# Fewer state turns, more adding DMAs, moved x transposes and a row-tiled last down in a layer kernel (selective scan plus mixture of experts)

## Chip, cores and metric

One core of one Trainium2 chip runs the whole program. The metric is the device time of one launch in microseconds, as the median of several runs. Times inside the program come from one profiled execution.

## What is computed

The input x has 2 batches of 512 tokens of width 256. The output is x + attention part + feed-forward part, both of the layer-normed x. Cut to what matters:

```python
xn = _layernorm(x)
# selective scan, 16 states per channel
x_dbl = jnp.einsum('bld,kd->blk', xn, W_xproj)           # 64 for delta, 16 B, 16 C
delta = jax.nn.softplus(jnp.einsum('blr,dr->bld', delta, W_dt) + b_dt)
deltaA = jnp.exp(delta[..., None] * A)
BX = delta[..., None] * Bmat[:, :, None, :] * x[..., None]
h = dA * h + bx                                          # over 512 tokens
y = jnp.einsum('bdn,bn->bd', h, c)                       # sum over the 16 states
y = y + D * x
# feed-forward: 8 experts of 176 units (top 2 by softmax), and 704 shared units
moe_out = jnp.einsum('te,eth->th', C, expert_out)        # expert: silu(x@wg) * (x@wu) @ wd
shared = jax.nn.sigmoid(x @ Wsg) * swiglu(x, Sg, Su, Sd)
out = x + y + moe_out + shared
```

## The kernel before

The feed-forward part is dense: the 2,112 units of all experts and of the shared part are cut into 17 chunks m (16 of 128 units, the last of 64), and each chunk is done for both batches b. `FFN` lists these 34 pairs (m, b); its index is k, the step of the main loop. The first 7 chunks are done for batch 0 (k = 0 to 6), then for batch 1 (k = 7 to 13), the others for both in turn. Per k: PE projects up and gate (`project`, L915: 6 matmuls each, high and low parts of the operands), ACT takes tanh or silu of the gate, DVE weighs up by the router's gates (`qs`, L775) and combines (`ag`, L789, or `hid`, L797), POOL or DVE multiplies to `hid` (L403), and PE adds `hid` times the down weights into the PSUM accumulator of the batch (`down`, L977), one step of k later.

The scan has 2 x 16 states s; state s is done in step k = s + 2 (`LEAD`), on 2 x 128 channels as partitions and 512 tokens as columns. `bb` and `cc` are B and C rows of the state, loaded by SP from DRAM and spread over the partitions, three buffers each. POOL multiplies u = delta times x by `bb` (`drive`, L389, state s + 1 in the step of state s), ACT makes the decay exp(delta A) in PSUM (L570), DVE scans (L748, two per state) and weighs with `cc` (`weigh_h`, L759) into `hc`, which has six slots. The sum over the states is not made by an engine: POOL issues a DMA that adds slot s - 2 onto slot s (`add_link`, L411), so even and odd states form two chains. Where a chain ends, PE turns the slot into the accumulator with eight 128x128 transposes (`turn_chain`, L985). Batch 0 has four such ends (states 6, 7, 14, 15), batch 1 two (27, 28), and the states 29 to 31 are turned one by one. A DMA also adds D x onto states 1 and 17 (`add_skip`, L434).

Every engine's order is written out by hand. On PE, step k is gate and up, then down(k - 1), then a turn where k - 4 is an end. The x transposes of batch 1 (`turn_x(1)`, L876) stand behind down(2) at k = 4. On POOL, step k is drive, low part of the next weights (L370), the odd DMAs (delta of batch 1 at k = 10, L423, and the skip), link(k - 2), and hidden(k). On SP, step k is the load of `bb` for state k + 1, a weight chunk when its slot is free (L288), and the load of `cc` for state k + 1; at k = 8 and 9 also the rows of batch 1 and four small loads. DVE's weigh_h of state s waits until the slot, last used by state s - 6, has been read:

```python
if s - HS in ENDS:
    dve.wait_ge(chain_done, ENDS.index(s - HS) + 1)
elif s >= HS:
    dve.wait_ge(summed[s % 2], 16 * links_upto(s - HS + 2))
```

At the end DVE makes the last hid of 64 units (`hidden_last`), PE does the last down with 64 rows, telling DVE after half of it (`down_half`), and DVE adds each half of the tokens to x (`finish`, L820), after which SP and ACT store.

Of the kernel before, what the change touches and what calls it, by code (L numbers as in the profile page):

```python
# [5 lines left out]
ALU = mybir.AluOpType  # L6
# [6 lines left out]
P = 128  # L13
NB = 2
L = 512
H = 256
KC = H // P
TB = L // P
# [32 lines left out]

DIRECT = S - 3
STARTS = [0, 1, N // 2, N // 2 + 1, N, N + 1]
LINKS = [s for s in range(DIRECT) if s not in STARTS]
ENDS = [s for s in LINKS if s + 2 in STARTS or s + 2 >= DIRECT]
HS = 6

SKIP = (1, N + 1)  # L60

# [40 lines left out]
def build(nc, x, w, wproj, wdt, alog, dskip, consts, out):  # L102
    ctx = ExitStack()
    with ctx:
# [3 lines left out]
        def sem(name):  # L108
            return ctx.enter_context(nc.semaphore(name))

        def sems(name, n):
            return [sem(f"{name}{k}") for k in range(n)]
# [104 lines left out]
        hid_ready = sem("hid_ready")  # L217
        hid_last = sem("hid_last")
        down_done = sem("down_done")
        down_half = sem("down_half")  # L220
        bx_ready = sem("bx_ready")
        dA_ready = sem("dA_ready")
        scanned = sem("scanned")
        hc_ready = sem("hc_ready")
        y_done = sem("y_done")
        summed = sems("summed", 2)
        chain_done = sem("chain_done")
        skip_ready = sem("skip_ready")
        skip_in = sem("skip_in")
# [128 lines left out]
        def _(pool):  # L358
# [46 lines left out]
            def add_link(s):  # L405
# [3 lines left out]
                if s - 2 in SKIP:  # L409
                    pool.wait_ge(skip_in, 16 * (SKIP.index(s - 2) + 1))  # L410
                pool.dma_start(hc[:, s % HS, :, :], hc[:, (s - 2) % HS, :, :], accum_op=ALU.add)\  # L411
                    .then_inc(summed[s % 2], 16)

            def add_x():
                pool.wait_ge(xl_set, 1)
                pool.wait_ge(xnT_act, NB)
                pool.dma_start(xl[:, :, tokens(1)].bitcast(F32), xnT[:, :, tokens(1)], accum_op=ALU.add)\
                    .then_inc(xl_in, 16)
# [27 lines left out]
            for k in range(1, NF - 1):  # L446
                if k == 7:
                    replicate(1)
                if k >= LEAD:
                    drive(k - LEAD + 1)  # L450
                for m in range(3, CHUNKS):
                    if (m == k + 2 if m < WS else m == FULL and k == first_k(m) - 2):
                        low_w(m)
                    elif WS <= m < FULL and 2 <= first_k(m) - k <= 3:
                        low_half(m, first_k(m) - k - 2)
                if k == 5:
                    add_x()
                if k == 10:
                    add_delta()
                if k == 13:  # L460
                    make_u()
                if k - LEAD in SKIP:
                    add_skip(SKIP.index(k - LEAD))
                if k - LEAD in LINKS:
                    add_link(k - LEAD)
                if k not in HERE:
                    hidden(k)
# [191 lines left out]
        def _(dve):  # L659
# [91 lines left out]
            def weigh_h(s, kc):  # L751
                dve.wait_ge(scanned, KC * s + kc + 1)
                if kc == 0:
                    dve.wait_ge(c_in[s % 3], 16 * (s // 3 + 1))
                    if s - HS in ENDS:
                        dve.wait_ge(chain_done, ENDS.index(s - HS) + 1)
                    elif s >= HS:
                        dve.wait_ge(summed[s % 2], 16 * links_upto(s - HS + 2))
                dve.tensor_tensor(hc[:, s % HS, kc, :], ps[:, DA + kc, :], cc[:, s % 3, :], ALU.mult)\  # L759
                   .then_inc(hc_ready, 1)  # L760
# [42 lines left out]
            def hidden_last(k):  # L803
                dve.wait_ge(ag_ready, k + 1)
                dve.wait_ge(q_ready, k + 1)
                dve.wait_ge(down_done, k - 1)
                dve.tensor_tensor(units(hid, k), units(ag, k), units(qs, k), ALU.mult).then_inc(hid_last, 1)

            def finish(b):
                dve.wait_ge(chain_done, sum(s < N * (b + 1) for s in ENDS))  # L810
                if b:
                    dve.wait_ge(y_done, S - DIRECT)
                last = max(k for k in range(NF) if FFN[k][1] == b)
                for k in range(2):
                    if last == NF - 1 and k == 0:
                        dve.wait_ge(down_half, 1)
                    else:
                        dve.wait_ge(down_done, last + 1)
                    t = slice(TB * b + 2 * k, TB * b + 2 * k + 2)
                    dve.tensor_tensor(xt[:, t, :], xt[:, t, :], acc(b)[:, 2 * k:2 * k + 2, :], ALU.add)\  # L820
                       .then_inc(y_final, 1)
# [41 lines left out]
        def _(pe):  # L863
# [95 lines left out]
            def down(k):  # L959
                m, b = FFN[k]  # L960
                first = m == 0
                if first:
                    pe.wait_ge(delta_ready, KC)
                    if b:
                        pe.wait_ge(z_out, KC)
                pe.wait_ge(w_in[m % WS], 16 * (m // WS + 1))
                if k in HERE:
                    pe.wait_ge(ag_ready, k + 1)
                elif k < NF - 1:
                    pe.wait_ge(hid_ready, hidden_by(k))  # L970
                else:
                    pe.wait_ge(hid_last, 1)
                rows_used = P if whole(k) else HALF
                for j in range(TB):
                    if k == NF - 1 and j == 2:
                        last.then_inc(down_half, 1)
                    last = pe.matmul(acc(b)[:, j, :], units(hid, k)[:, j * P:(j + 1) * P],  # L977
                                     w_r[0:rows_used, m % WS, 2 * KC * P:],
                                     start=first and j % 2 == 0, stop=True, skip_group_check=True)
                last.then_inc(down_done, 1)  # L980

            def turn(s, kc):
# [4 lines left out]
                return last  # L987

            def turn_chain(s):
                pe.wait_ge(summed[s % 2], 16 * links_upto(s))  # L990
                for kc in range(KC):
                    last = turn(s, kc)
                last.then_inc(chain_done, 1)
# [26 lines left out]
            turn_gates(0)  # L1020
            gated(1)
            for k in range(2, 5):
                up(k)
                gated(k)
                down(k - 2)
            turn_x(1)
            down(3)
            for k in range(5, NF):
                if k in SILU:
                    gated(k)  # L1030
                up(k)
                if whole(k) and k not in SILU:
                    gated(k)
                if k == 6:
                    turn_small(1)
                if k == 7:
                    turn_gates(1)
                    full_rank(1, 0)
                if k == NF - 1:
                    turn_y(S - 2)  # L1040
                down(k - 1)
                if k - 2 - LEAD in ENDS:
                    turn_chain(k - 2 - LEAD)
                if k - LEAD in (DIRECT, S - 1):
                    turn_y(k - LEAD)
                if k == 5:
                    project_x(1)
                if k == 7:
                    full_rank(1, 1)
# [56 lines left out]
```

## Time and profile before

| what | value |
|---|---|
| median of 3 runs | 191.5 us (191.38 to 191.85) |
| profiled execution, its own time | 192.26 us |
| its span, first to last instruction | 190.5 us |
| mean granted clock of TensorE | 0.998 of full speed |
| HBM read, written | 24.80 MB, 1.18 MB |
| DMA moved in all | 40.58 MB, mean 213 GB/s |

The profiled execution is one launch; its own time has 1.8 us around the span. All positions below are microseconds from the start of the span. A timeline row names an engine's idle time before an instruction in brackets, with what ended it.

### The profile page before, as it was taken

How to read it: one execution, taken by the hardware profiler on the slowest of the kernel's cores; microseconds unless marked ns; L12 is line 12 of the kernel's file. 1: busy time of each engine (PE TensorE's matmuls, PEld its weight loads, DVE VectorE, ACT ScalarE, POOL GpSimd, SP SyncE). 2: the span in 40 equal slices, each digit the busy share in tenths (PEclk: the TensorE clock that was granted, in tenths of full speed). 3: DMA queues.
4: the chain of work that ended last, by engine and by line, in shares of the span. 5: the costliest groups of instructions: out<-in, count | busy, mean ns of one | idle time of the engine just before them, and what ended most of it. 6: DMA issues, size and time to landing. Idle time of an engine off the chain costs nothing.

```text
span 190.5 us, 2730 instructions
## 1 busy us (share of the span) xinstructions
PE 179.5 (94%) x807; PEld 139.8 (73%) x807; DVE 175.1 (92%) x265; ACT 118.5 (62%) x174; POOL 154.2 (81%) x120
## 2 busy tenths in 40 slices
PE   7779796999999999998999999999999999999992
PEld 2336584886877888886887788887787777778781
DVE  1699999998699998999999999999999999999992
ACT  2289995374436695857786976767777685342310
POOL 1054799999869997899999996989998999997600
PEclk9999999999999999999999999999999999999999
DMA  6844952699987999899999995999999999893006
GB/s 170 283 159 97 342 210 110 182 225 197 192 207 140 184 247 216 260 336 283 255 201 247 285 273 162 261 233 247 252 252 257 275 280 265 210 228 78 0 0 222
DMA packets 18905, 40.58 MB, mean 213 GB/s; under 512 B 2249, under 2 KB 4618, under 8 KB 18890
## 3 DMA queue, kind: packets, MB, share of 16 engines
q1 hardware_dynamic: 14202, 25.73, 42.6%
q0 software_dynamic: 4144, 14.16, 39.1%
q10 hardware_dynamic: 544, 0.52, 0.8%
q8 instruction: 6, 0.10, 0.2%
q14 instruction: 9, 0.07, 0.1%
HBM read 24.80 MB, written 1.18 MB: 136 GB/s over the span
## 4 chain that ended last, share of the span: by engine, by line
PE 53%; DVE 21%; issue 8%; DMA 7%; ACT 5%; POOL 3%; SPq 1%; DVEq 0%; POOLq 0%; ACTq 0%
PE ps L915 28%; PE ps L977 18%; DVE ps L748 11%; PE ps L985 4%; DMA w_r<-w 4%; DVE qs L775 4%; DVE hc L759 4%; DMA hc<-hc 3%; POOL bx L389 1%; DVE ag L789 1%; POOL hid L403 1%; PE ps L896 1%; PE ps L886 1%; ACT wg_h L501 1%; ACT L595 1%
## 5 line engine op out<-in xcount | busy, mean ns | idle before, releaser
L389 POOL TENSOR_TENSOR bx<-u,bb 128x1024 f32<-128x1024 f32 x31 | 79.4, 2561 | 1.5 <-issue 1.5
L748 DVE TENSOR_TENSOR_SCAN ps<-ps,bx 128x512 f32<-128x512 f32 x64 | 74.8, 1214 | 0.4 <-POOL bx L389 0.3
L977 PE MATMUL ps<-w_r,hid 128*128 128x256 f32 (+1 forms) x272 | 64.5, 380 | 0.3 <-POOL hid L403 0.3
L915 PE MATMUL ps<-xh,wg_h 128*128 128x512 f32 x130 | 55.5, 427 | 3.6 <-DVE qs L775 2.8
L977 PEld LDWEIGHTS ps<-w_r,hid 128*128 128x128 f32 (+1 forms) x272 | 51.0, 189 | 9.5 <-issue 1.7
L915 PE MATMUL ps<-xl,wg_h 128*128 128x512 f32 x130 | 51.3, 395 | 0.0
L915 PE MATMUL ps<-xh,wg_l 128*128 128x512 f32 x130 | 51.3, 395 | 0.0
L570 ACT ACTIVATE ps<-delta,A 128x512 f32<-128x512 f32 x64 | 41.7, 684 | 3.9 <-DVE hc L759 3.8
L585 ACT ACTIVATE th<-ps 128x512 f32<-128x512 f32 (+1 forms) x25 | 14.9, 596 | 46.1 <-PE ps L915 46.1
L759 DVE TENSOR_TENSOR hc<-ps,cc 128x512 f32<-128x512 f32 x64 | 40.5, 675 | 0.0
L403 POOL TENSOR_TENSOR hid<-ag,qs 128x512 f32<-128x512 f32 (+1 forms) x22 | 30.5, 1386 | 5.1 <-DVE ag L789 2.9
L915 PEld LDWEIGHTS ps<-xh,wg_h 128*128 128x128 f32 x130 | 24.4, 188 | 13.5 <-issue 8.3
L915 PEld LDWEIGHTS ps<-xh,wg_l 128*128 128x128 f32 x130 | 24.4, 188 | 5.9
L915 PEld LDWEIGHTS ps<-xl,wg_h 128*128 128x128 f32 x130 | 24.5, 188 | 5.0 <-issue 0.5
L411 POOL DMA_DIRECT2D hc<-hc x23 | 24.1, 1047 | 1.8 <-DVE hc L759 0.9
L775 DVE TENSOR_TENSOR qs<-ps,cb 128x512 f32<-128x512 f32 x32 | 21.9, 683 | 0.3
L362 POOL TENSOR_TENSOR wg_l<-w_r,wg_h 128x512 fp32r<-128x512 f32 (+1 forms) x8 | 10.4, 1304 | 11.6 <-ACT wg_h L501 10.5
L789 DVE SCALAR_TENSOR_TENSOR ag<-th,ps 128x512 f32<-128x512 f32 (+1 forms) x23 | 15.7, 681 | 4.1 <-ACT th L585 3.9
L370 POOL TENSOR_TENSOR wg_l<-w_r,wg_h 128x256 fp32r<-128x256 f32 x18 | 16.1, 896 | 0.0
L638 ACT ACT_TABLE_LOAD x9 | 11.5, 1283 | 0.2
L617 ACT ACT_TABLE_LOAD x9 | 11.5, 1283 | 0.2
L501 ACT ACTIVATE wg_h<-w_r 128x512 fp32r<-128x512 f32 (+1 forms) x17 | 10.3, 608 | 1.6 <-DMA w_r<-w 1.6
(90 smaller groups left out, 127.4 us busy)
## 6 DMA issues: line engine op xcount, KB each, us to landing
hc<-hc POOLq DMA_DIRECT2D x23, 512.0 KB, 7.2
bb<-rows SPq DMA_DIRECT2D x32, 256.0 KB, 5.2
cc<-rows SPq DMA_DIRECT2D x32, 256.0 KB, 4.8
w_r<-w SPq DMA_DIRECT2D x17, 384.0 KB, 7.4
hc<-soft POOLq DMA_DIRECT2D x2, 512.0 KB, 5.9
out<-xt SPq DMA_DIRECT2D x3, 256.0 KB, 2.3
xt<-x SPq DMA_DIRECT2D x1, 512.0 KB, 6.9
xl<-xnT POOLq DMA_DIRECT2D x1, 512.0 KB, 6.7
```

Of the source, the lines that this page charges most:

```text
L370: pool.tensor_tensor(wg_l[:, s, c], w_r[:, s, c], wg_h[:, s, c].bitcast(F32), ALU.subtract)\
L389: pool.tensor_tensor(bx[:, s % 2, :, :], u[:, :, tokens(b)], bs[:, None, :].to_broadcast([P, KC, L]), ALU.mult).then_inc(bx_ready, KC)
L403: pool.tensor_tensor(units(hid, k), units(ag, k), units(qs, k), ALU.mult).then_inc(hid_ready, 1)
L411: pool.dma_start(hc[:, s % HS, :, :], hc[:, (s - 2) % HS, :, :], accum_op=ALU.add)\
L570: act.activation(ps[:, DA + kc, :], delta[:, kc, tokens(b)], ACT.Exp, scale=A[:, kc * N + n:kc * N + n + 1]).then_inc(dA_ready, 1)
L585: act.activation(units(th, k), gate_rows(k), ACT.Tanh, scale=0.5).then_inc(th_ready, 1)
L748: dve.tensor_tensor_scan(ps[:, DA + kc, :], ps[:, DA + kc, :], bx[:, s % 2, kc, :], 0.0, ALU.mult, ALU.add).then_inc(scanned, 1)
L759: dve.tensor_tensor(hc[:, s % HS, kc, :], ps[:, DA + kc, :], cc[:, s % 3, :], ALU.mult)\
L775: dve.tensor_tensor(units(qs, k), up_rows(k), weight, ALU.mult).then_inc(q_ready, 1)
L789: dve.scalar_tensor_tensor(units(ag, k), units(th, k), 1.0, gate_rows(k), ALU.add, ALU.mult)\
L915: last = pe.matmul(ps[:, bank, :], gate_up(wt, m, part * KC + kc), xs[:, kc, tokens(b)], start=kc == 0 and k == 0, stop=kc == KC - 1 and k ...
L977: last = pe.matmul(acc(b)[:, j, :], units(hid, k)[:, j * P:(j + 1) * P], w_r[0:rows_used, m % WS, 2 * KC * P:], start=first and j % 2 == 0 ...
```

## The change

Three edits.

1. Batch 0's states form two chains of eight instead of four of four: states 8 and 9 are linked too, a further adding DMA (`fold`, at k = 19 on POOL) puts state 14's slot onto state 15's, and PE turns one slot at k = 22 (`TURNS`) instead of four at k = 10, 11, 18 and 19. DVE's weigh_h of state 20 waits for the fold, that of state 21 for the turn.
2. `turn_x(1)` on PE stands ahead of up(4) instead of behind down(2).
3. The last down is made in two row tiles: DVE writes hid of tokens 0 to 255 to partitions 0 to 63 and of tokens 256 to 511 to partitions 64 to 127, the down weights of the 64 units lie in both halves of the partitions (`down_order`), and PE alternates matmuls between the two halves. `down_half` is gone; both adds wait for the whole.

```diff
 DIRECT = S - 3
-STARTS = [0, 1, N // 2, N // 2 + 1, N, N + 1]
+STARTS = [0, 1, N, N + 1]
 LINKS = [s for s in range(DIRECT) if s not in STARTS]
-ENDS = [s for s in LINKS if s + 2 in STARTS or s + 2 >= DIRECT]
+FOLD = N + 3
+ENDS = [N - 1, DIRECT - 2, DIRECT - 1]
 HS = 6
+TURNS = {FOLD + 3: ENDS[0], S - 1: ENDS[1], S: ENDS[2]}
...
+            def fold():
+                for s in (N - 2, N - 1):
+                    pool.wait_ge(summed[s % 2], 16 * links_upto(s))
+                pool.dma_start(hc[:, (N - 1) % HS, :, :], hc[:, (N - 2) % HS, :, :], accum_op=ALU.add)\
+                    .then_inc(folded, 16)
...
+                if k == FOLD:
+                    fold()
                 if k - LEAD in LINKS:
                     add_link(k - LEAD)
...
-                    if s - HS in ENDS:
+                    if s - HS == N - 2:
+                        dve.wait_ge(folded, 16)
+                    elif s - HS in ENDS:
                         dve.wait_ge(chain_done, ENDS.index(s - HS) + 1)
...
-                dve.tensor_tensor(units(hid, k), units(ag, k), units(qs, k), ALU.mult).then_inc(hid_last, 1)
+                for i in range(2):
+                    t = slice(i * L // 2, (i + 1) * L // 2)
+                    dve.tensor_tensor(hid[i * HALF:(i + 1) * HALF, k % 2, t], ag[0:HALF, k % 2, t], qs[0:HALF, k % 2, t],
+                                      ALU.mult).then_inc(hid_last, 1)
...
-                    if last == NF - 1 and k == 0:
-                        dve.wait_ge(down_half, 1)
-                    else:
-                        dve.wait_ge(down_done, last + 1)
+                    dve.wait_ge(down_done, last + 1)
...
+            def down_last(k, m, b):
+                pe.wait_ge(hid_last, 2)
+                for j in range(TB // 2):
+                    for i in range(2):
+                        t = TB // 2 * i + j
+                        r = slice(HALF * i, HALF * i + HALF)
+                        last = pe.matmul(acc(b)[:, t, :], hid[r, k % 2, t * P:(t + 1) * P],
+                                         w_r[r, m % WS, 2 * KC * P:], start=False, stop=True, skip_group_check=True)
                 last.then_inc(down_done, 1)
...
             def turn_chain(s):
-                pe.wait_ge(summed[s % 2], 16 * links_upto(s))
+                if s < N:
+                    pe.wait_ge(folded, 16)
+                else:
+                    pe.wait_ge(summed[s % 2], 16 * links_upto(s))
...
             for k in range(2, 5):
+                if k == 4:
+                    turn_x(1)
                 up(k)
                 gated(k)
                 down(k - 2)
-            turn_x(1)
             down(3)
...
-                if k - 2 - LEAD in ENDS:
-                    turn_chain(k - 2 - LEAD)
+                if k in TURNS:
+                    turn_chain(TURNS[k])
```

The first place is POOL from k = 10 to k = 12. `delta<-soft` is the softplus of batch 1's delta, `hc<-hc` a link, `bx<-u,bb` drive, `wg_l` a low weight part. What an instruction waits for stands in brackets. Before:

```order
L389 TENSOR_TENSOR bx<-u,bb 128x1024 [waits scanned,b_in0]
L423 DMA delta<-soft 128x2x512 [waits z_out,soft_ready]
L403 TENSOR_TENSOR hid<-ag,qs 128x512 [waits down_done,q_ready,ag_ready]
L389 TENSOR_TENSOR bx<-u,bb 128x1024 [waits scanned,b_in1]
L370 TENSOR_TENSOR wg_l<-w_r,wg_h 128x256 [waits wh_ready]
L403 TENSOR_TENSOR hid<-ag,qs 128x512 [waits down_done,q_ready,ag_ready]
L389 TENSOR_TENSOR bx<-u,bb 128x1024 [waits scanned,b_in2]
L370 TENSOR_TENSOR wg_l<-w_r,wg_h 128x256 [waits wh_ready]
L411 DMA hc<-hc 128x1024 [waits summed0,hc_ready]
```

Now:

```order
L392 TENSOR_TENSOR bx<-u,bb 128x1024 [waits scanned,b_in0]
L432 DMA delta<-soft 128x2x512 [waits z_out,soft_ready]
L414 DMA hc<-hc 128x1024 [waits summed0,hc_ready]
L406 TENSOR_TENSOR hid<-ag,qs 128x512 [waits down_done,q_ready,ag_ready]
L392 TENSOR_TENSOR bx<-u,bb 128x1024 [waits scanned,b_in1]
L373 TENSOR_TENSOR wg_l<-w_r,wg_h 128x256 [waits wh_ready]
L414 DMA hc<-hc 128x1024 [waits summed1,hc_ready]
L406 TENSOR_TENSOR hid<-ag,qs 128x512 [waits down_done,q_ready,ag_ready]
L392 TENSOR_TENSOR bx<-u,bb 128x1024 [waits scanned,b_in2]
```

Two links were put in, behind the delta DMA and a step later, and the link of k = 12 now waits for the landing of the one of k = 10 instead of that of k = 8.

The second place is POOL at k = 19, the skip of batch 1 and what follows. Before:

```order
L434 DMA hc<-soft 128x1024 [waits hc_ready,skip_ready]
L403 TENSOR_TENSOR hid<-ag,qs 128x512 [waits down_done,q_ready,ag_ready]
L389 TENSOR_TENSOR bx<-u,bb 128x1024 [waits scanned,b_in1]
L370 TENSOR_TENSOR wg_l<-w_r,wg_h 128x256 [waits wh_ready]
L411 DMA hc<-hc 128x1024 [waits summed0,hc_ready]
```

Now:

```order
L443 DMA hc<-soft 128x1024 [waits hc_ready,skip_ready]
L420 DMA hc<-hc 128x1024 [waits summed1,summed0]
L406 TENSOR_TENSOR hid<-ag,qs 128x512 [waits down_done,q_ready,ag_ready]
L392 TENSOR_TENSOR bx<-u,bb 128x1024 [waits scanned,b_in1]
L373 TENSOR_TENSOR wg_l<-w_r,wg_h 128x256 [waits wh_ready]
```

The fold stands between the skip and hidden(19), and waits for both chains.

## Rows read from the trace of the kernel before

**Rows 1.** The page: busy us of each engine, share of the span.

```profile
PE 179.5 (94%) x807; PEld 139.8 (73%) x807; DVE 175.1 (92%) x265; ACT 118.5 (62%) x174; POOL 154.2 (81%) x120
```

**Rows 2.** Chain of waits: start us, us, what; the first and last of four turns.

```profile
38.18 0.87 PE ps L876 x8
...
72.30 0.87 PE ps L985 x8
...
117.02 0.87 PE ps L985 x8
```

**Rows 3.** Timeline of PE: start us, us, instruction [idle before <-releaser].

```profile
33.40 0.47 PE L915 MATMUL ps<-xh,wg_h 128*128 128x512 f32 x1 [1.78 <-DVE qs L775]
```

**Rows 4.** Timeline of DVE at k = 5, 11, 15, 19, 21 and 23.

```profile
44.26 0.69 DVE L789 SCALAR_TENSOR_TENSOR ag<-th,ps 128x512 f32<-128x512 f32 x1 [0.93 <-ACT th L585]
...
76.64 0.69 DVE L789 SCALAR_TENSOR_TENSOR ag<-th,ps 128x512 f32<-128x512 f32 x1 [0.34 <-ACT th L585]
...
92.95 2.34 DVE L748 TENSOR_TENSOR_SCAN ps<-ps,bx 128x512 f32<-128x512 f32 x2
...
115.96 0.69 DVE L789 SCALAR_TENSOR_TENSOR ag<-th,ps 128x512 f32<-128x512 f32 x1 [0.27 <-ACT th L585]
...
125.88 0.69 DVE L789 SCALAR_TENSOR_TENSOR ag<-th,ps 128x512 f32<-128x512 f32 x1 [0.30 <-ACT th L585]
...
135.26 0.68 DVE L789 SCALAR_TENSOR_TENSOR ag<-th,ps 128x512 f32<-128x512 f32 x1
```

**Rows 5.** Timeline of POOL from k = 10 to k = 14.

```profile
71.31 1.22 POOL L423 DMA_DIRECT2D delta<-soft  x1
...
79.90 2.38 POOL L389 TENSOR_TENSOR bx<-u,bb 128x1024 f32<-128x1024 f32 x1 [0.56 <-issue]
...
82.93 0.86 POOL L411 DMA_DIRECT2D hc<-hc  x1
84.02 2.39 POOL L389 TENSOR_TENSOR bx<-u,bb 128x1024 f32<-128x1024 f32 x1 [0.23 <-issue]
...
89.98 2.66 POOL L389 TENSOR_TENSOR bx<-u,bb 128x1024 f32<-128x1024 f32 x1
```

**Rows 6.** The load of `bb` for state 12, its issue and landing.

```profile
L299 SPq DMA_DIRECT2D bb<-rows x1: 487/487/487, 76.9 to 76.9; - x1
...
DMA to landing us min/median/max: 7.0/7.0/7.0
```

**Rows 7.** Timeline of SP: the weight load at k = 8.

```profile
63.34 0.33 SPq L288 DMA_DIRECT2D w_r<-w  x1
```

**Rows 8.** Stretches: us, busy (x) of PE, PEld, DVE, ACT, POOL, clock, DMA share, GB/s.

```profile
77.00:84.00 7.00, 7.00 (x37) 5.95 (x36) 6.91 (x10) 5.80 (x8) 6.20 (x6) 1.00 0.88 296
...
92.00:113.00 21.00, 21.00 (x97) 17.15 (x96) 20.62 (x27) 16.40 (x23) 20.77 (x17) 1.00 0.99 244
113.00:118.00 5.00, 5.00 (x28) 4.25 (x27) 4.73 (x7) 2.95 (x5) 3.30 (x4) 1.00 0.62 192
```

**Rows 9.** The page: queue 0 over the whole span, and issues with us to landing.

```profile
q0 software_dynamic: 4144, 14.16, 39.1%
...
hc<-hc POOLq DMA_DIRECT2D x23, 512.0 KB, 7.2
```

**Rows 10.** DMA queues from 108 to 113 us: packets, MB, share of 16 engines.

```profile
q0 software_dynamic: 148, 0.54, 54.4%
q1 hardware_dynamic: 368, 0.77, 43.0%
```

**Rows 11.** Chain of waits at the end: start us, us, what.

```profile
182.58 1.73 PE ps L977 x8
184.30 0.87 PE ps L985 x8
185.18 1.94 PE ps L977 x8
...
187.14 0.69 DVE xt L820
```

More of the change, by code:

```diff
@@ L219, in build @@
         down_done = sem("down_done")
-        down_half = sem("down_half")
         bx_ready = sem("bx_ready")
@@ L226, in build @@
         summed = sems("summed", 2)
+        folded = sem("folded")
         chain_done = sem("chain_done")
@@ L971, in down @@
                 else:
-                    pe.wait_ge(hid_last, 1)
+                    return down_last(k, m, b)
                 rows_used = P if whole(k) else HALF
                 for j in range(TB):
-                    if k == NF - 1 and j == 2:
-                        last.then_inc(down_half, 1)
                     last = pe.matmul(acc(b)[:, j, :], units(hid, k)[:, j * P:(j + 1) * P],
@@ L979, in down @@
                                      start=first and j % 2 == 0, stop=True, skip_group_check=True)
+                last.then_inc(down_done, 1)
+            def down_last(k, m, b):
[6 more added lines that the diff above has]
+                                         w_r[r, m % WS, 2 * KC * P:], start=False, stop=True, skip_group_check=True)
                 last.then_inc(down_done, 1)
@@ L1074 @@
     order[FULL, :HALF] = SHARED * FULL + np.arange(HALF)
+    down_order = order.copy()
+    down_order[FULL, HALF:] = order[FULL, :HALF]
     gu = np.stack([gate, up])[:, :, order].reshape(2, KC, P, CHUNKS, P).transpose(3, 2, 0, 1, 4).copy()
@@ L1089 @@
         "x": f(L0_attn_x).reshape(NB * L, H),
-        "w": np.concatenate([gu, down[order]], axis=2),
+        "w": np.concatenate([gu, down[down_order]], axis=2),
         "wproj": np.concatenate([wx[:R].T, np.zeros((H, 1), np.float32), f(L0_ffn_Wr), f(L0_ffn_Wsg), wx[R:R + N].T,
```

## The prediction

> **What bounds the kernel now.** I read the page's busy shares first. PE is busy for 94% of the span, DVE 92%, POOL 81% [rows 1]: three engines are nearly full, so each term must be asked who waits. The chain of waits comes next. It is PE without a break from 33.4 to 81.2 us and mostly PE from 88.4 to 125, then DVE to 170, then PE to the end. The transposes that the change moves or removes are pieces of it: 0.87 us at 38.18, and four turns of the states of 0.87 us each, the first at 72.30, the last at 117.02 [rows 2]. Being a piece of the chain is not yet a gain: DVE runs beside it with small gaps only, and these gaps are the most that a faster PE can give back in that stretch. The timelines of PE and DVE show them [rows 3, 4]. Then the timeline of POOL and the landings of the broadcast rows `bb` [rows 5, 6], and last the DMA share by stretches and the queues [rows 8, 9, 10], because the change pays for PE's turns with three more DMAs of 512 KB.
>
> In what follows k is the step of the main loop, s = k - 2 the state; "link(s)" is the DMA that adds one state onto the next, "drive(s)" POOL's multiply with `bb`.
>
> **1. The x transposes into PE's gap.** PE stood still for 1.78 us before 33.40, waiting for DVE's qs of k = 3 [rows 3]. The eight transposes (0.87 us, [rows 2]) need only qs and ag of k = 2 and the xn tiles, all done earlier, so they fit into the gap, and everything behind 38.18 on PE comes 0.87 us sooner. DVE follows: at k = 5 it had waited 0.93 us for the tanh behind PE [rows 4]. Term: -0.87 us from k = 5 on. If the cover were gone (PE not idle there) it would be 0. The SP queue moves with it: the w load at 63.34 was issued when the down of k = 7 ended [rows 7].
>
> **2. No turns at k = 10 and 11.** PE is 2 x 0.87 = 1.74 us freer, but DVE only waited 0.34 us at 76.64 [rows 4]; between there and 95 its gaps on PE are under 0.1 us. Term: -0.34 us. So at k = 12 the loop would like to be 0.87 + 0.34 = 1.2 us early.
>
> **3. What takes their place: link(8) at k = 10, link(9) at k = 11.** This is where I expect the loss. POOL's drive(11) and drive(12) were not waiting for an engine. They began at 79.90 and 84.02, each after an idle time (0.56 and 0.23 us) [rows 5], and the `bb` rows of state 12, issued at 76.9, landed 7.0 us later, at 83.9 [rows 6]: POOL began 0.1 us after the landing. So the loop was already held by DMA at this place. The two links fall exactly here: link(8) stands right behind the delta DMA of 71.31, link(9) behind the next low part, and link(10), which was free to go at 82.93, now waits for link(8) to land, with drive(12) queued behind it on POOL.
>
> Price of a link: queue 0 took 39.1% of 190.5 us for 27 transfers of 512 KB (23 links, 2 skips, xl, delta), 2.76 us of all 16 engines each [rows 9]. Free room: from 77 to 84 us the share was 0.88, so 0.12 x 7 = 0.84 us [rows 8]; behind that it is 0.99 up to 113. Drive(12) needs both its row and link(8), so it is late by at least 2.76 - 0.84 = 1.9 us, and by 2 x 2.76 - 0.84 = 4.7 us if link(9) also goes ahead. A third look: with both queues loaded, 108 to 113 us, queue 1 moved 0.77 MB in 5 us, 154 GB/s [rows 10], against 296 GB/s when it ran alone from 77 to 84 [rows 8]; the 6.9 us from 77 to the landing would become 13.3, 6.4 us late. I take the middle of the first two, 3.3 us, as the third row counts the fixed part of a landing as if it scaled. Drive(12) then begins at 84.02 - 0.87 + 3.3 = 86.45.
>
> From drive(12) POOL runs through w's low part, u and link(11) to drive(13), 89.98 - 84.02 = 5.96 us later, which takes 2.4 us; DVE's scan(13) at 92.95 had only 92.95 - 92.4 = 0.55 us of slack [rows 4, 5]. New scan(13): 86.45 + 5.96 + 2.4 = 94.8, which is 1.9 us later than before and swallows terms 1 and 2. Behind it DVE is full and gives nothing back. Term for the stage, with 1 and 2 in it: +1.9 us; ends -1.2 (nothing held up) and +4.9 (6.4 us late).
>
> The Trainium skill (DMA: Bandwidth & Descriptors, Queues, rings and completion order) says each engine takes turns between its queue rows packet by packet. By that rule neither queue can be starved, and queue 1 is cut by its share of turns: the sum would go by the third look, the upper end. The rows of 77 to 84 cannot show it, as queue 0 was empty then; those of 108 to 113 agree in kind.
>
> **4. The second pair.** The turns at k = 18 and 19 cost DVE 0.27 us at 115.96 and 0.30 at 125.88 [rows 4]. The one turn that stays is now at k = 22, in a loop of the same lengths: the ag read at 135.26 had no gap [rows 4] and should get one of about 0.5. Term: -0.57 + 0.5 = -0.1 us; ends -0.6 and +0.3. Weigh of state 20 waits for the fold, which is issued at k = 19, three steps ahead; of state 21 for the turn at k = 22, in front of which DVE has two scans (2.3 us) to do. Both 0.
>
> **5. Debt in the queues.** Of 5.5 us added, 0.84 found room and the stage grew 2.8 us against the shifted plan, so some 1.9 us are still owed at 93. From 113 to 118 the share was 0.62, 1.9 us of room [rows 8], and the fold (2.76 us) goes there. POOL waits on each link for the one two before, and landings of links took 7.2 us as a median [rows 9]. I add +0.3 us; ends 0 and +1.5. POOL's three more issues (0.9 us each) lie inside its waits.
>
> **6. The last down.** Before: the eight passes run from 185.18 to 187.12, the second add at 187.14 to 187.83 [rows 11]. If the two row tiles run side by side they take half, 0.97 us, to 186.15; but the early add beside PE is gone, and both adds follow: 186.2 + 0.6 + 0.69 = 187.5. Term: -0.35 us. If they don't overlap: 187.14 + 0.6 + 0.69 = 188.4, +0.6 us. No row shows two tiles at once. A 64-row down costs 1.94 us and a 128-row one 1.73 [rows 11], so one tile keeps half the array idle for the full price; nearest to that I take the gain. DVE's hid in two pieces (0.3 us more as an estimate, half of 0.68 plus a start) is covered by the eight transposes from 184.30 to 185.17. The Trainium skill (TensorEngine Tiling (Array Packing), Theoretical Speedup) states up to twice the speed at contract sizes of 64 or less; by it the term is -0.35.
>
> **Sum.** The profiled execution took 192.26 us (span 190.5), 0.76 above the median of 191.5; changes are added to the median. +1.9 - 0.1 + 0.3 - 0.35 = +1.75: **193.2 us**.
>
> **Rivals.**
> A. The queues absorb the links (both are in flight, and landings have slack): drive(12) starts by 83.7, nothing is late. -0.87 - 0.34 - 0.1 - 0.35 = -1.7, **189.8 us**. For it: 296 GB/s shows that queue 1 has reserve, and drive(13) at 89.98 already had no idle time before it [rows 5]. Against it: the zero slack of 79.90 and 84.02, and a share of 0.99 behind.
> B. Gain and loss cancel: the floor of 1.9 us holds, drive(12) at 85.05, scan(13) at 93.4, +0.5; with -0.1 and -0.35, **191.5 us**.
> C. POOL is held longer: link(8) lands behind the rows and the w load that SP issued meanwhile, and link(10) holds drive(12) to 88 or later. scan(13) +3.5 us or more: **195 us** and up. It decides when link(8) lands behind 87.
> D. The row tiles don't overlap: +0.95 us on any of these, 194.2 on my forecast. Chance 0.35, inside the others.
>
> **Numbers.** Forecast 0.40 (192.1 to 194.5), A 0.32, B 0.16, C 0.12. The range leaves out the far part of C and the best corner of A: 189.6 to 195.4 us. What a measurement of this kernel can tell from no change is 0.3%, 0.57 us: faster 0.32 (A), same 0.14, slower 0.54 (forecast, C and the edge of B).
>
> **What would show it.** Term 1: PE's idle before the up of k = 4 under 1 us and the whole loop 0.87 us early at k = 6 to 9. Term 2: no gap of DVE at k = 11. Term 3: drive(12) between 85 and 89, an idle time of POOL before link(10) or drive(12), and a wait of DVE or ACT for it at k = 13 to 15; wrong if drive(12) starts before 84. Term 4: DVE gaps at k = 19 and 21 gone, one at k = 23. Term 5: links that wait for links behind 118. Term 6: the last passes in about 1 us. The forecast is wrong as a whole if scan(13) comes before 92.95.

## The result, and the profile after

| | before | after |
|---|---|---|
| median of the runs | 191.51 us (191.38 to 191.85) | 195.63 us (194.43 to 196.19) |
| profiled execution | 192.26 us, span 190.5 | 196.19 us, span 194.4 |
| TensorE clock granted, mean of the span | 0.998 | 0.981 |

The ratio is 1.0201, 95% interval 1.0176 to 1.0225: 3.85 us slower. The median, 195.63 us, lies beyond the 195.4 us at which the range ended. An execution more than 1.5% above the fastest of its kernel counts as slow: it stays in the medians and ranges below, and the ratios leave it out, which matters for e8, e13 and e16.

The page's busy lines. PE has 24 matmuls fewer (three turns of eight) and is still busy for 0.4 us more than before [rows 1]. The line of the granted clock, in 40 slices of 4.86 us, says where: a 5 and a 7 stand in it, from 87.5 to 97.2 us. The same line of the kernel before, the last one here, has 9 in every slice.

```profile
PE 179.9 (93%) x783; PEld 138.4 (71%) x783; DVE 175.1 (90%) x266; ACT 118.8 (61%) x174; POOL 156.9 (81%) x123
...
PEclk9999999999999999995799999999999999999999
...
PEclk9999999999999999999999999999999999999999
```

The x transposes (timeline of PE) lie in the gap of [rows 3], 0.92 us of it is left:

```profile
30.82 1.04 PE L889 MATMUL ps<-con,xn 128*128 128x128 f32 x8
32.78 0.47 PE L928 MATMUL ps<-xh,wg_h 128*128 128x512 f32 x1 [0.92 <-DVE qs L788]
```

From k = 6 on the loop is 1.49 us ahead of before; 0.62 us of that was there at k = 4, ahead of the edit, from the start-up of this execution. So the edit gave 0.87 us.

POOL from k = 10 on, against [rows 5]. link(8) and link(9) go out at 70.60 and 76.11; then drive(11) stands idle for 2.62 us and drive(12) for 2.04:

```profile
70.60 1.36 POOL L414 DMA_DIRECT2D hc<-hc  x1
...
76.11 1.02 POOL L414 DMA_DIRECT2D hc<-hc  x1
...
81.08 2.38 POOL L392 TENSOR_TENSOR bx<-u,bb 128x1024 f32<-128x1024 f32 x1 [2.62 <-issue]
83.43 0.72 POOL L373 TENSOR_TENSOR wg_l<-w_r,wg_h 128x256 fp32r<-128x256 f32 x1
84.09 0.86 POOL L414 DMA_DIRECT2D hc<-hc  x1
86.99 2.34 POOL L392 TENSOR_TENSOR bx<-u,bb 128x1024 f32<-128x1024 f32 x1 [2.04 <-issue]
...
92.90 2.64 POOL L392 TENSOR_TENSOR bx<-u,bb 128x1024 f32<-128x1024 f32 x1
```

The view names no releaser, the loads do. The `bb` rows of states 11 and 12, issue and landing, and last those of state 11 in the kernel before:

```profile
L302 SPq DMA_DIRECT2D bb<-rows x1: 1095/1095/1095, 71.7 to 71.7; - x1
...
DMA to landing us min/median/max: 9.2/9.2/9.2
...
L302 SPq DMA_DIRECT2D bb<-rows x1: 1462/1462/1462, 76.2 to 76.2; - x1
...
DMA to landing us min/median/max: 10.7/10.7/10.7
...
L299 SPq DMA_DIRECT2D bb<-rows x1: 1236/1236/1236, 73.3 to 73.3; - x1
...
DMA to landing us min/median/max: 6.5/6.5/6.5
```

71.7 + 9.2 = 80.9 and 76.2 + 10.7 = 86.9: POOL began 0.1 to 0.2 us after each. The first took 2.7 us more than before, the second 3.7 [rows 6]. Link(10) at 84.09 waited for nothing, link(8) having landed at 70.6 + 10.1 = 80.7.

Three engines then hand the delay on. DVE:

```profile
83.56 2.35 DVE L759 TENSOR_TENSOR_SCAN ps<-ps,bx 128x512 f32<-128x512 f32 x2 [2.80 <-POOL bx L392]
...
89.44 2.35 DVE L759 TENSOR_TENSOR_SCAN ps<-ps,bx 128x512 f32<-128x512 f32 x2 [0.33 <-POOL bx L392]
...
94.75 0.69 DVE L788 TENSOR_TENSOR qs<-ps,cb 128x512 f32<-128x512 f32 x1 [1.79 <-PE ps L928]
95.48 0.69 DVE L810 SCALAR_TENSOR_TENSOR hid<-ps,qs 128x512 f32<-128x512 f32 x1
96.08 1.22 DVE L759 TENSOR_TENSOR_SCAN ps<-ps,bx 128x512 f32<-128x512 f32 x1
```

PE, waiting for DVE's hid, stands for 4.17 us, and then runs its next matmuls at 0.63 us each instead of 0.39:

```profile
89.25 0.76 PE L928 MATMUL ps<-xh,wg_h 128*128 128x512 f32 x1 [4.17 <-DVE hid L814]
89.82 0.63 PE L928 MATMUL ps<-xl,wg_h 128*128 128x512 f32 x1
```

The stretches (columns as in [rows 8]) show the clock at 0.50, the 1.2 GHz level, behind that idle time, and the DMA share at 1.02 where it was 0.88 and at 0.99 where it was 0.62:

```profile
77.00:84.00 7.00, 6.99 (x31) 5.55 (x30) 4.17 (x7) 4.11 (x6) 4.38 (x4) 1.00 1.02 263
88.00:94.00 6.00, 4.75 (x11) 3.80 (x12) 4.50 (x6) 2.92 (x3) 6.00 (x5) 0.50 0.93 270
...
113.00:118.00 5.00, 5.00 (x23) 4.01 (x23) 4.87 (x7) 3.71 (x6) 5.00 (x4) 1.00 0.99 275
```

Scan(13) starts at 96.08 instead of 92.95 [rows 4], scan(14) is 3.33 us later than before. That distance hardly changes any more: 0.72 us less by scan(20), as the waits of k = 19 and 21 [rows 4] are gone, 0.56 us more at scan(22), where DVE's ag now waits behind the turn of k = 22, and 3.20 us at scan(30). At scan(31) it is 3.52: the ag ahead of it waits 0.23 us for ACT, which it did not before.

```profile
138.43 0.69 DVE L802 SCALAR_TENSOR_TENSOR ag<-th,ps 128x512 f32<-128x512 f32 x1 [0.47 <-ACT th L596]
```

The tail (chain of waits, against [rows 11]):

```profile
187.92 0.87 PE ps L1008 x8
188.79 1.09 PE ps L1001 x8
...
189.96 0.40 issue
190.36 0.69 DVE xt L833
```

The two row tiles do run side by side, 1.09 us for what took 1.94. But of the adds one lay beside PE and the other began 0.02 us behind it [rows 11]; now both lie behind it, and the first begins after 0.48 us: from the last down's start to the end of the last add it is 190.36 + 1.28 - 188.79 = 2.85 us; before it was 187.83 - 185.18 = 2.65. Behind the last add the span goes on for 2.8 us where it was 2.7, and the slowest store of the output lands 2.7 us after its issue instead of 2.3.

### The profile page after: what moved, and what is told of

It reads as the page before. It is cut to its first block, busy times and chain, and to the rows that moved or that the text cites. A ratio compares the mean times of both kernels' runs of the same rounds, so it can differ in the third digit from the quotient of the medians.

```text
span 194.4 us, 2689 instructions
## 1 busy us (share of the span) xinstructions
PE 179.9 (93%) x783; PEld 138.4 (71%) x783; DVE 175.1 (90%) x266; ACT 118.8 (61%) x174; POOL 156.9 (81%) x123
## 4 chain that ended last, share of the span: by engine, by line
PE 36%; DVE 24%; DMA 14%; issue 9%; POOL 8%; ACT 6%; DVEq 1%; POOLq 0%; ACTq 0%
PE ps L928 18%; DMA hc<-hc 13%; PE ps L988 11%; DVE ps L759 9%; DVE hc L772 3%; POOL bx L392 3%; DVE qs L788 3%; PE ps L1008 2%; POOL hid L406 2%; PE ps L899 2%; DMA xt<-x 2%; ACT ps L581 2%; DVE u L729 1%; DVE ag L802 1%; PE ps L909 1%
## 5 line engine op out<-in xcount | busy, mean ns | idle before, releaser
L392 POOL TENSOR_TENSOR bx<-u,bb 128x1024 f32<-128x1024 f32 x31 | 83.6, 2697 | 4.7 <-issue 4.7
L988 PE MATMUL ps<-w_r,hid 128*128 128x256 f32 (+1 forms) x264 | 62.8, 381 | 0.8 <-POOL hid L406 0.8
L928 PE MATMUL ps<-xh,wg_h 128*128 128x512 f32 x130 | 56.7, 436 | 6.7 <-DVE hid L814 4.2
L988 PEld LDWEIGHTS ps<-w_r,hid 128*128 128x128 f32 (+1 forms) x264 | 49.7, 191 | 10.6 <-issue 3.3
L928 PE MATMUL ps<-xh,wg_l 128*128 128x512 f32 x130 | 52.3, 402 | 0.0
L928 PE MATMUL ps<-xl,wg_h 128*128 128x512 f32 x130 | 52.3, 402 | 0.0
L406 POOL TENSOR_TENSOR hid<-ag,qs 128x512 f32<-128x512 f32 (+1 forms) x22 | 34.9, 1587 | 3.0 <-DVE ag L802 2.2
L928 PEld LDWEIGHTS ps<-xh,wg_h 128*128 128x128 f32 x130 | 25.0, 192 | 17.2 <-issue 11.9
L414 POOL DMA_DIRECT2D hc<-hc x25 | 29.7, 1190 | 2.4 <-DMA hc<-hc 1.6
L373 POOL TENSOR_TENSOR wg_l<-w_r,wg_h 128x256 fp32r<-128x256 f32 x18 | 18.8, 1047 | 0.0
```

The costliest lines, as they stand in the source:

```text
L373: pool.tensor_tensor(wg_l[:, s, c], w_r[:, s, c], wg_h[:, s, c].bitcast(F32), ALU.subtract)\
L392: pool.tensor_tensor(bx[:, s % 2, :, :], u[:, :, tokens(b)], bs[:, None, :].to_broadcast([P, KC, L]), ALU.mult).then_inc(bx_ready, KC)
L406: pool.tensor_tensor(units(hid, k), units(ag, k), units(qs, k), ALU.mult).then_inc(hid_ready, 1)
L928: last = pe.matmul(ps[:, bank, :], gate_up(wt, m, part * KC + kc), xs[:, kc, tokens(b)], start=kc == 0 and k == 0, stop=kc == KC - 1 and k ...
```

## The experiments

All medians are of single executions, and ratios are to the kernel before on the same chip (191.41 to 191.57 us there). e5, e13, e14, e16 and e17 leave out part of batch 0's sum over the states, as their texts say, and serve only to put a price on the links.

| run | median (range) us | ratio, 95% interval |
|---|---|---|
| e1 x transposes alone | 190.41 (190.32 to 190.83) | 0.9951, 0.9937 to 0.9964 |
| e2 row tiles alone | 192.0 (191.5 to 192.94) | 1.0028, 1.0015 to 1.0040 |
| e3 chains and fold alone | 194.64 (194.13 to 196.63) | 1.0158, 1.0134 to 1.0181 |
| e4 transposes and tiles | 190.93 (190.63 to 191.68) | 0.9972, 0.9956 to 0.9988 |
| e5 no link(8), no link(9) | 190.62 (190.04 to 191.29) | 0.9952, 0.9934 to 0.9970 |
| e6 clock held | 195.64 (194.87 to 196.14) | 1.0212, 1.0173 to 1.0250 |
| e7 small loads at k = 28 | 193.21 (191.49 to 194.19) | 1.0081, 1.0046 to 1.0116 |
| e8 no fold | 195.88 (193.47 to 196.79) | 1.0147, 1.0081 to 1.0213 |
| e9 fold, first pair as before | 190.75 (190.59 to 190.83) | 0.9958, 0.9944 to 0.9972 |
| e10 e7 and link(10) behind drive(12) | 191.57 (190.52 to 193.15) | 1.0011, 0.9989 to 1.0034 |
| e11 e1 and small loads at k = 28 | 190.53 (190.37 to 190.95) | 0.9950, 0.9937 to 0.9962 |
| e12 e10 without the row tiles | 191.64 (190.63 to 192.55) | 0.9995, 0.9972 to 1.0019 |
| e13 link(8) alone | 191.55 (190.75 to 196.35) | 1.0009, 0.9983 to 1.0035 |
| e14 link(9) alone | 191.41 (190.12 to 192.85) | 1.0000, 0.9972 to 1.0028 |
| e15 e9 without the row tiles | 190.64 (190.23 to 190.86) | 0.9957, 0.9945 to 0.9970 |
| e16 both links at half size | 192.38 (190.17 to 196.70) | 1.0015, 0.9985 to 1.0045 |
| e17 e16 with the clock held | 192.39 (191.84 to 192.61) | 1.0036, 1.0019 to 1.0053 |

**The edits apart, e1 to e4.** Each takes hunks of the diff above: e1 only `turn_x(1)`, e2 only the last down, e3 only the chains, the fold and the turns, e4 the first two.

> Only the second edit: the eight x transposes of batch 1 ahead of up(4), the rest as before. Theory (they lie in PE's idle time, and the loop is 0.87 us earlier from k = 5 on, with the rows of state 11 and 12 moving along): 0.9 us faster, 190.6. Rival (the rows of state 11 and 12 land by the DMA's pace, not by PE's, so what PE gains is waited away by drive(11) and drive(12)): within 0.3 us of 191.5, and a DVE wait at k = 13 of about 0.4 us that the kernel before has not.

> Only the third edit: the last down in two row tiles. Theory from the profile of the changed kernel (the tiles overlap, 1.1 us instead of 2.0, but both adds now stand behind the whole down, and the first starts 0.4 us after it): 0.1 to 0.3 us slower than before, 191.7. Rival, as forecast: 0.35 us faster, 191.15.

> Only the first edit: two chains of eight, the fold, one turn for batch 0. Theory (the whole loss is the two links at k = 10 and 11, which make the rows of states 11 and 12 late, and the slower clock that follows PE's wait): 4 us slower, 195 to 196, with POOL waiting 2 us or more before drive(11) and drive(12). Rival (the loss needs the earlier loop of the second edit, which brings the links nearer to the backlog of the loads): 1 to 2 us slower, 193.

> The second and third edit, chains and turns as before. Theory: the sum of the two edits alone, about 190.8 (0.9 faster by the transposes, 0.2 slower by the tiles). Rival (part of the loss lies in the second or third edit): 191.5 or more.

In us of 191.4: e1 -0.94, e2 +0.54, e4 -0.54, e3 +3.0. The x transposes are the only edit that pays. The whole change less e4 is 2.01 + 0.28 = 2.29%, 4.4 us: more than e3's 3.0. The likely reason is that the stage that the links hold up swallows what the x transposes gave (0.9 us); it is argued, as the one profile of e3 is of its longest execution, 196.63 us. e3's median, 194.64, lies between its theory (195 to 196) and its rival (193); POOL waited 4.03 us before drive(11) and 1.76 before drive(12).

A wait such as e1's rival named is there too, two steps later: with the x transposes alone DVE waits 0.48 us for POOL at scan(13), and drive(12) comes no sooner than 15.83 us after drive(9) where it was 15.04. The median kept the full gain all the same.

**Which part of the chains, e5, e8, e9.** e5 leaves out the two new links, e8 the fold, e9 keeps the fold and turns the first pair as before.

```diff
-STARTS = [0, 1, N, N + 1]
+STARTS = [0, 1, N // 2, N // 2 + 1, N, N + 1]
```

> The changed kernel with link(8) and link(9) left out: the states 0 to 7 of batch 0 are missing from the sum that is turned at k = 22, and PE has no turn for them. Everything else, the fold and the later turn too, stays. Theory (the two 512 KB transfers at k = 10 and 11 make the bb rows of states 11 and 12 late, and PE's long wait behind them lowers its clock): bb(12) lands about 7 us after its issue instead of 10.7, PE's clock stays at 1.00 in 88 to 94 us, and the time falls to 190 to 191 us. Rival (the loss comes from the fold, or from the longer distance to the turn at k = 22): it stays at 194 or above.

> The changed kernel without the fold: link(8) and link(9) stay, but the two chains of batch 0 end apart, and their two turns stand at k = 18 and 19 as in the kernel before. Theory (link(8) and link(9) are the whole loss, the fold and the single turn are worth -0.1 us together with what they do to the queues): 195 to 196 us, within 0.5 us of the change, with scan(13) as late as in the change. Rival (the fold costs much in the later stage): 194 us or less.

> The changed kernel with the first pair of turns as in the kernel before (no link(8), no link(9)); of the chains only the second pair is folded, with one turn at k = 22. Theory (the two links at k = 10 and 11 are the whole loss, the fold costs nothing at k = 19 to 22): 190.3 to 191.2 us, within 0.4 us of the kernel with only the x transposes and the row tiles changed (190.93). Rival (three 512 KB transfers more are three times one cost, wherever they stand): 191.7 us or more.

Without the two links the loss is gone, with them and without the fold it stays (1.0147, which rests on two of e8's four executions). In the profile of e5 the rows of state 12 land 7.7 us after their issue instead of 10.7, POOL's waits for the two drives are 0.86 and 0.97 us, DVE does not wait at either (it waits 0.79 us for the next drive), and the clock is at 1.00 throughout:

```profile
78.50 2.37 POOL L392 TENSOR_TENSOR bx<-u,bb 128x1024 f32<-128x1024 f32 x1 [0.86 <-issue]
...
83.34 2.36 POOL L392 TENSOR_TENSOR bx<-u,bb 128x1024 f32<-128x1024 f32 x1 [0.97 <-issue]
```

A third DMA of the same size, the fold, costs nothing at k = 19 (e9 against e4: 190.75 and 190.93). So three transfers more are not three times one price: it depends on the place.

**How much of each link, e13, e14, e16.** e13 and e14 leave out one link (`STARTS` with 9 or with 8 added), e16 halves both:

```diff
+                c = slice(0, 1 if s in (8, 9) else KC)
-                pool.dma_start(hc[:, s % HS, :, :], hc[:, (s - 2) % HS, :, :], accum_op=ALU.add)\
+                pool.dma_start(hc[:, s % HS, c, :], hc[:, (s - 2) % HS, c, :], accum_op=ALU.add)\
```

> The changed kernel with link(9) left out (the odd states 1 to 7 of batch 0 are missing from the sum), link(8) stays. It loads queue 0 from 70.6 us on, beside the rows of states 11 and 12. Theory (cost by bytes, each link costs about half of the 5 us between 190.62 and 195.63): 192.5 to 193.8 us. Rival (link(8) alone does it, as it meets the small loads and holds bb(11)): 194.5 us or more.

> The changed kernel with link(8) left out (the even states 0 to 6 of batch 0 are missing from the sum), link(9) stays. It is issued at 76 us, when the rows of state 11 are about to land. Theory (cost by bytes): 192.5 to 193.8 us. Rival (link(8) alone does it): 190.6 to 191.5 us.

> The changed kernel with link(8) and link(9) at half their size: they add only the first half of the channels (kc = 0), 256 KB instead of 512 KB each. Theory (cost by bytes): 192.5 to 193.8 us. Rival (a transfer costs by being there, by its issue and its wait): 194.5 us or more.

Both readings that I had put down fell. By the medians one link costs 0.9 us (link(8)) or 0.8 us (link(9)) over e5's 190.62, and both cost 5.0: the loss is not in proportion to the bytes, and link(8) alone does not make it, though e14 taken by itself lies where that rival had it. It can make it in single executions, however: three of e13's ten took 194.15 to 196.35 us, at a mean clock of 0.98 to 0.99, as long as the change, while none of e14's was above 192.85. Both profiles are of short executions (190.75 and 190.32 us) and show neither the usual price nor the long ones. That the first 512 KB find slack and the second none fits these numbers, but no trace shows it. The two halves of e16, as many bytes as one link, cost 1.8 us by the median; by the ratio, 1.0015, they cannot be told from one whole (1.0009 and 1.0000).

**What stands in front of the rows, e7, e10, e12.** On SP's queue four small loads of the shared expert's factors (two of 80 and two of 48 KB) stand between the rows of state 10 and those of state 11. The timeline of SP, after:

```profile
65.55 0.67 SPq L302 DMA_DIRECT2D bb<-rows  x1
66.26 0.85 SPq L313 DMA_DIRECT2D cbs<-cb  x1
67.15 1.66 SPq L314 DMA_DIRECT2D cbs<-cb  x1
68.86 1.38 SPq L313 DMA_DIRECT2D cbs<-cb  x1
70.28 0.72 SPq L314 DMA_DIRECT2D cbs<-cb  x1
71.05 0.60 SPq L308 DMA_DIRECT2D cc<-rows  x1
71.70 1.09 SPq L302 DMA_DIRECT2D bb<-rows  x1
```

e7 moves them to k = 28 (they are first read at 176 us), e10 also takes link(10) behind drive(12), e12 is e10 with the last down as before:

```diff
-                if k == 9:
+                if k == 28:
                     for b in range(NB):
                         spread_shared(b)
...
                     drive(k - LEAD + 1)
+                if k == 13:
+                    add_link(10)
...
-                if k - LEAD in LINKS:
+                if k - LEAD in LINKS and k != 12:
```

> The changed kernel with the loads of the shared expert's factors moved from k = 9 to k = 28 on SP's queue. They consist of many small packets and stand in the queue just ahead of the rows of states 11 and 12. Theory 1 (each small packet waits for its turn beside the link's packets, so that their number makes the bb rows late): bb(11) and bb(12) land 2 us or more sooner, and the time is 191.5 to 193.5 us. Theory 2 (the bytes of the links take the DMA engines' time, these loads hold few bytes): no change, 195 to 196 us.

> The changed kernel with the small loads moved to k = 28, and with link(10) behind drive(12) on POOL's queue instead of ahead of it. Theory (with the rows early, what held drive(12) was link(10)'s wait of 1.81 us for the landing of link(8)): drive(12) starts at about 81 to 82 us instead of 83.9, scan(13) no longer waits 1.45 us for it, and the time falls from 193.2 to 190.8 to 191.8 us. Rival (the DMA engines are the bound of the stage, in whatever order POOL asks them): 192.5 to 193.7 us.

> The changed kernel with its last down as before, the small loads at k = 28 and link(10) behind drive(12). Theory: the saved turns are worth what DVE waited for them, 0.34 and 0.1 us, so 190.0 to 190.6 us, no more than 0.4 us below the x transposes alone. Rival (the chains cost DMA time in any arrangement): 191 us or more.

e7 gave 2.4 us back. The rows of state 11 are issued at 65.4 instead of 71.7 and land 8.3 us later, at 73.7, those of state 12 at 70.0 instead of 76.2; in the change SP was held for 4.6 us by issuing the small loads. Whether the issuing or the packets count for more was not separated. The rest of the loss has changed its cause. POOL in e7:

```profile
83.29 0.87 POOL L414 DMA_DIRECT2D hc<-hc  x1 [1.81 <-DVE ps L759]
83.89 2.65 POOL L392 TENSOR_TENSOR bx<-u,bb 128x1024 f32<-128x1024 f32 x1
```

The view blames DVE's scan for the 1.81 us, but that had ended long before; what had just ended is link(8), issued at 70.6, landed 12.2 us later, at 82.8. This is rival C's mechanism, which stood just behind the one of the forecast. With link(10) out of the way (e10) drive(12) starts at 80.88 and the time falls by another 1.6 us. What is left over e5, 1 us, is POOL's next wait for a link: link(8) now takes 14.0 us and link(9) 12.5, link(10) waits for the first to 84.66 and link(11) for the second to 89.01, and drive(13) starts at 89.61, with DVE waiting 1.49 us. So the order of the DMAs only chooses who waits. In the best order found the change is no faster than the kernel before (191.57), and without the row tiles (191.64) it is 1.2 us behind e1, 0.8 by the ratios: the theory of e12 fell, its rival held. In every order tried the links cost time in this stage, where the DMA share in e10 is 1.09 from 77 to 84 us and 1.06 from 84 to 94.

**The clock, e6, e17.** 16 matmuls of zeros onto the accumulator keep PE busy in its wait, in the change (e6) and in e16 (e17):

```diff
+                if k == 13:
+                    for _ in range(16):
+                        pe.matmul(ps[:, ACC, :], warm[:, 0:P], warm[:, :], start=False, stop=True,
+                                  skip_group_check=True)
```

> The changed kernel with 16 matmuls of zeros, added onto the accumulator behind the work of k = 13, so that PE is busy in most of its 4.2 us wait. Theory (of the 1.2 us that scan(13) came later than the forecast, most is PE's work of k = 14 at the 1.2 GHz level after the wait): the granted clock stays near 1.00 in 88 to 94 us, the twelve matmuls of the up of k = 14 take about 3 to 3.5 us instead of 5.5, and the time is 193.5 to 194.5 us. Rival (POOL's late drive sets scan(13) and all behind it, and the clock costs nothing): 195.2 to 195.9 us, like the change.

> The kernel with link(8) and link(9) at half their size, and with the 16 matmuls of zeros behind the work of k = 13. Theory (TensorE's lower clock was on the path there, DVE's qs of k = 14 waited 2.21 us for it, and it explains the long executions, up to 196.7 us at a mean clock of 0.98): every execution at 0.99 or above, median 190.8 to 192.0 us, none above 193.5. Rival (the clock only follows what makes the executions long, as in e6): the same spread, 190 to 196.7 us, with a median of 192 or more.

The stretch of e6 behind them:

```profile
88.00:94.00 6.00, 4.48 (x20) 3.68 (x20) 5.83 (x9) 4.15 (x6) 6.00 (x5) 1.00 0.94 252
```

The clock stays at 1.00, the up takes its usual 0.39 us a matmul, and the time does not change: 195.64. My theory of e6 fell. DVE, which had waited for PE until 94.75, waits for POOL instead:

```profile
95.59 2.35 DVE L759 TENSOR_TENSOR_SCAN ps<-ps,bx 128x512 f32<-128x512 f32 x2 [1.35 <-POOL bx L392]
```

POOL's drive(13) ended at 95.54 in the change too (92.90 + 2.64), so the slow matmuls could cost no more than the 0.5 us to 96.08. Where POOL is earlier they do cost. In the profiled execution of e16 (194.63 us) drive(13) ended at 92.4, PE had stood 3.29 us and come back at the lower level, and DVE waited for it alone:

```profile
93.49 0.69 DVE L789 TENSOR_TENSOR qs<-ps,cb 128x512 f32<-128x512 f32 x1 [2.21 <-PE ps L929]
```

With the zeros (e17, on another chip) the long executions are gone: its ten lie between 191.84 and 192.61 at clocks of 0.994 to 1.0, e16's eight between 190.17 and 196.70, the longest at 0.98. The median did not fall, against what I expected, and the shortest execution is 1.7 us longer than e16's. The zeros themselves may be a part of that. In the profile of e17 they run for 3.62 us, beyond the end of hid at 87.77:

```profile
85.00 3.62 PE L1076 MATMUL ps<-warm 128*128 128x512 bf16 x16
88.27 0.59 PE L929 MATMUL ps<-xh,wg_h 128*128 128x512 f32 x1
```

DVE waits 0.26 us for PE there, and then 0.19 us for POOL, so in this execution it cost nothing; in one with a shorter wait of PE the zeros would stand in the way for longer, which no profile shows.

**A better version, e11, e15.**

> The kernel before with the x transposes moved and the small loads at k = 28, all else as before. Theory (without the two links DVE is the bound from k = 12 on and the rows' lateness costs POOL slack only): 190.1 to 190.5 us, like the x transposes alone (190.41). Rival (the rows of states 11 and 12 were on the path before the change too, POOL stood 0.56 and 0.23 us for them): 189.5 to 190.0 us.

> The kernel before with the x transposes moved and only the second pair folded, the last down as before. Theory (the parts add: 190.75 us for the fold with the row tiles, less 0.5 us of the tiles): 190.1 to 190.4 us. Rival (they do not add, the x transposes alone are the floor): 190.4 to 190.6 us.

Neither beats e1. e11 is as its theory had it, though 0.03 us outside: the rows' lateness cost POOL only slack in the kernel before. The fold in place of two turns is worth nothing, and e15's theory fell: it is 0.1 us faster than e9, which has the row tiles, not 0.5. The best of all kernels here is e1, the x transposes alone, 190.41 us, 0.5% faster than before.

## Why the prediction was right or wrong

The sign and the place were right, the size was not: +1.75 us forecast, +3.85 by the ratio (+4.1 by the medians), outside the range. By its terms:

1. **The x transposes.** Right: the gap took them, 0.87 us in the profile, 0.94 in e1. In the change nothing of it is left at scan(13), as term 3 says.
2. **No turns at k = 10 and 11.** Right in the profile: the wait of 0.34 us at k = 11 is gone, scan(10) gains 0.43 us. Swallowed too.
3. **Links against rows: the failed step, in size.** The mechanism (rows that land late, no slack behind) is what e5 shows. Forecast for the stage was +1.9 us. Counted from this execution's own start-up, which was 0.62 us sooner, it cost 3.33 + 0.62 = 3.95. The step that failed is "I take the middle of the first two, 3.3 us". Drive(12) began at 86.99; by the forecast's own terms it would have begun without the links at 84.02 - 0.87 - 0.62 = 82.53, so it was 4.46 us late, 1.16 more than 3.3; the third look's 6.4 was too high.
   Not all of the 4.46 is the links'. From the start of drive(9) to that of drive(12) it is 15.04 us before, 15.65 in e5 and 19.49 in the change: the links made 3.84, and 0.6 is there without them, as the rows of state 12 do not come sooner with the loop (7.7 us from issue to landing in e5 for 7.0).
   What the step left out are the rows of state 11, which took 9.2 us instead of 6.5 and held drive(11) for 2.62 us, and the small loads ahead of them on SP's queue, which I had not looked at. These stand there before the change too and cost nothing (e11); beside the links e7 prices them at 2.4 us.
   The rest of the miss is 0.24 us in drive(13), for which the sum took 2.4 us where [rows 5] have 2.66, so that scan(13) had 0.31 us of slack and not 0.55; at most 0.54 us in the clock; and 0.2 at scan(14): 1.16 + 0.24 + 0.54 + 0.2 = 2.1 us, the 2.05 between 1.9 and 3.95.
   The Trainium skill (DMA: Bandwidth & Descriptors, Queues, rings and completion order) has the engines taking turns between queues by packet. The rows agree in that neither queue starved and both slowed: link(8) took 10.1 us, the rows 10.7, and in e10 and e7, where the rows were asked earlier, it was the link that took 14.0 and 12.2. The third look, by which the sum would have gone under that rule, gave the rows 13.3 us; the measurement decides, 10.7.
4. **The second pair.** Right: -0.72 + 0.56 = -0.16 us in the profile for -0.1, with a wait of 0.47 us at k = 23 for the forecast 0.5. e15 against e1 says +0.2 us by the medians, with intervals that overlap.
5. **Debt.** The share in 113 to 118 rose from 0.62 to 0.99, and landings of links from 7.2 to 8.0 us as a median. POOL waited 0.8 us for one at 135.54, and DVE for none: 0 instead of +0.3.
6. **The last down: wrong.** The tiles do overlap: the eight passes went from 1.94 to 1.09 us, 1.78 times as fast. The Trainium skill (TensorEngine Tiling (Array Packing), Theoretical Speedup) states up to twice. But -0.35 us became +0.54 (e2, 0.29 to 0.77), of which the tail's rows show 0.2 up to the last add and 0.1 in the stores behind it. The sum had taken the passes at 0.97 us and the adds 0.05 us behind them; they took 1.09, and the first add began 0.48 us after their end. The rest of e2's loss no row names, and it is not everywhere: e4 against e1 says +0.5 us, but e9 against e15 (0.9958 and 0.9957) nothing.

Terms 3 and 6 make up the miss: 2.05 + 0.9 us, less the 0.3 of term 5 that did not come, for 2.1 us by the ratio and 2.4 by the medians.

Of the rivals, A is refuted: drive(12) did not start by 83.7. So is B, which had it at 85.05. C forecast the time (195 us and up) with the wrong wait: link(8) landed at 80.7, not behind 87. e7 shows it as the bound next in line. D did not occur.

What was not foreseen at all is the clock: 0.50 in 88 to 94 us, behind PE's wait of 4.17 us. Its price here was small. The Trainium skill (TensorE: Matmul & The Clock Gate, What's actually happening) says that the clock is set by how busy PE has lately been, and the trace agrees; a forecast that holds the loop up for some us should ask what PE does meanwhile.

## What to carry to other kernels

Before a transfer is put into a stage, look at what stands just behind it and just ahead of it on every queue: by the medians 512 KB cost nothing at k = 19, under 1 us alone at k = 10 or 11, and 5 us as a pair there. Slack that one transfer uses is not there for the next. When a cause is removed, look at who waits next before you count the gain: behind the rows stood a link, behind the slow clock stood POOL. And two stages that overlap by a half (the early add beside PE) are worth about as much as making one of them twice as fast; price what is given up, with the time to start behind a semaphore.

## What the runs showed of the hardware

- After PE's idle time of 4.17 us (after) and 3.29 us (e16) the granted clock was 0.50 and 0.53 in the 6 us from 88 on, and 1.00 again from 96 and from 94 us; behind idle times of 1.52 us (e6) and 1.49 us (e7) it stayed at 1.00.
- How long a load holds its issuing queue does not go by its size: the four `cbs` loads of 80 and 48 KB held SP for 0.85, 1.66, 1.38 and 0.72 us, the 256 KB rows from 63 to 71 us in e7 for 0.32 to 0.83, and one of them in e10 for 2.12.
- Two row tiles of 64 rows did eight passes in 1.09 us, one tile in 1.94.
- The `bb` rows took 9.2 and 10.7 us to land beside two links, and 6.3 and 7.7 without them (e5).
